# Router logits summed in PSUM, routing weights transposed block by block, low weight halves formed earlier, and unread matmuls placed in seven waits

### What is the reference?

```python
def layernorm(x):                        # over the last axis, eps 1e-5, no scale or shift
    return (x - mean(x)) / sqrt(var(x) + 1e-5)

def ffn(h, router_w, router_b, w1, b1, w2, b2):        # h is 2048 x 128, 16 experts of width 256
    probs = softmax(h @ router_w + router_b)           # 2048 x 16
    topw, topi = top_k(probs, 4)
    c = one_hot(topi) * (topw / sum(topw)), summed     # 2048 x 16, four non-zero in each row
    return sum over e of (gelu(h @ w1[e] + b1[e]) @ w2[e] + b2[e]) * c[:, e]

def attention(h, wq, wk, wv, wo_w, wo_b):              # 16 heads of 8, rotary q and k, softmax over 2048 keys
    ...

x = x + 0.5 * ffn(layernorm(x), ...)
x = x + attention(layernorm(x), ...)
x = x + 0.5 * ffn(layernorm(x), ...)                   # the same weights as the first
```

### What was edited?

- The router's logits are summed in one PSUM bank by four products of 16 output rows, where two products of 32 rows were added by VectorE later. The selection reads the logits out of PSUM. In the second feed-forward, the logits of block 3 have a bank of their own.
- Block 0's routing weights are transposed alone, into `aux`; those of blocks 1 to 3 are transposed in the first three units of block 0. `copy_c2T` and `copy_cT` become separate copies.
- First feed-forward: each pair of `residue` products (which form the low halves of three weight chunks in PSUM) comes before a unit's `mids`, and ScalarE copies the first two low halves ahead of the `exp`.
- Second feed-forward: the projection comes ahead of the logits of block 0, VectorE adds the attention output ahead of `h_low(2)`, the `exp` table is loaded early by a one-column activation, selection is divided into `choose`, `rank`, `chosen` and `weigh` in a new order, and block 3's `weigh` follows the first gate.
- Unread products: 8 in place of two times 6 in the second routing; 3 in each feed-forward before the first spread; 3 in each of three waits at the end of the first feed-forward; 4 before the first scores and 3 in each of the first three half-steps of attention; 3 in one half-step of its last group. Attention's `keep_busy` has the identity as its stationary operand.

The diff, with unchanged lines mostly left out:

```diff
@@ -159,13 +159,14 @@
...
         rden = sb("rden", [P, TPB, HG])
-        lT = yl[0:2 * E, :]
+        lT = yl[0:E, :]
         cT = yl[2 * E:3 * E, :]
...
         acc, aux = pb("acc", [P, BLK]), pb("aux", [P, BLK])
-        c2_banks = (cb[:, 0, :], cb[:, 1, :], acc[:], aux[:])
+        logit = acc[:, 0:NT * E].rearrange("p (t e) -> p t e", e=E)
+        logit_last = mid[:, NB - 1, 0:NT * E].rearrange("p (t e) -> p t e", e=E)
@@ -198,6 +199,7 @@
...
         PART_OF_BLOCK = [0] * NB if first else [0] * LAST + [1]
+        LOGIT = (logit, logit_last)
         s_dve = sem("dve_chain")
@@ -210,7 +212,8 @@
...
         SLOTS = 4
-        UNREAD = 6
+        UNREAD = 8
+        AT_END = 3
         EARLY, EARLY_TILES = 1, slice(0, (NB - 1) * TPB)
@@ -337,8 +340,8 @@
...
                 act.wait_ge(s_lt, b + 1)
-                nc.scalar.activation(lT[:, b * BLK:(b + 1) * BLK], cb[0:2 * E, b % 2, :],
-                                     ACT.Identity, bias=rb[0:2 * E, 0:1]).then_inc(s_ltc, 1)
+                nc.scalar.activation(lT[:, b * BLK:(b + 1) * BLK], cb[0:E, b % 2, :],
+                                     ACT.Identity, bias=rb[0:E, 0:1]).then_inc(s_ltc, 1)
@@ -356,24 +359,27 @@
...
                     split_high(c, m)
+                copy_low(0)
+                copy_low(1)
                 exponential(0)
+                for n in range(2, len(LOW_BY_PE)):
+                    copy_low(n)
             else:
...
                 copy_h_high(2)
-                for b in range(LAST):
-                    copy_logits(b)
+                copy_logits(0)
+                copy_logits(1)
                 act.wait_ge(s_var, 1)
                 deviation(nc, ln, PARTS[1], s_sqrt)
+                copy_logits(2)
+                nc.scalar.activation(warm[:], ident[:, 0:1], ACT.Exp)
+                copy_h_high(LAST)
                 exponential(0)
-                copy_h_high(LAST)
                 copy_logits(LAST)
                 exponential(1)
-            if first:
-                for n in range(len(LOW_BY_PE)):
-                    copy_low(n)
@@ -386,8 +392,10 @@
...
                 act.wait_ge(s_ctp, b + 1)
-                nc.scalar.copy(cT[:, b * BLK:(b + 1) * BLK], c2_banks[b][2 * E:3 * E, :]).then_inc(s_cT, 1)
-                nc.scalar.copy(c2T[:, b * BLK:(b + 1) * BLK], c2_banks[b]).then_inc(s_c2T, 1)
+                nc.scalar.copy(c2T[:, b * BLK:(b + 1) * BLK], aux[:]).then_inc(s_c2T, 1)
+
+            def copy_cT(b):
+                nc.scalar.copy(cT[:, b * BLK:(b + 1) * BLK], aux[2 * E:3 * E, :]).then_inc(s_cT, 1)
@@ -396,8 +404,9 @@
...
                 if isinstance(b, int) and b == 0:
-                    if u + 2 < NB:
-                        copy_c2T(u + 2)
+                    if u + 1 < NB:
+                        copy_c2T(u + 1)
+                        copy_cT(u + 1)
                     if u == TURN - 1:
@@ -409,9 +418,9 @@
...
             gelu(0, 0)
+            copy_c2T(0)
             gelu(0, 1)
-            copy_c2T(0)
-            copy_c2T(1)
+            copy_cT(0)
             blocks_loop(act, step)
@@ -469,8 +478,8 @@
...
                 h_low(1)
+                add_attention()
                 h_low(2)
-                add_attention()
                 dve.wait_ge(s_sqrt, 1)
@@ -480,29 +489,30 @@
...
                 ts = PARTS[part]
-                n = ts.stop - ts.start
                 dve.wait_ge(s_lg, part + 1)
-                ch.link(nc.vector.tensor_reduce(lg[:, ts, :], acc[:, ts.start * 2 * E:ts.stop * 2 * E].rearrange(
-                    "p (t s e) -> p t e s", s=2, e=E), AX_X, ALU.add))
                 for t in range(ts.start, ts.stop):
-                    last = nc.vector.max(top8[:, t, :], lg[:, t, :])
+                    last = nc.vector.max(top8[:, t, :], LOGIT[part][:, t, :])
                 ch.link(last)
-                nc.vector.tensor_tensor(ct[:, ts, :], lg[:, ts, :], top8[:, ts, 0:1].to_broadcast([P, n, E]),
+                nc.vector.tensor_tensor(ct[:, ts, :], LOGIT[part][:, ts, :],
+                                        top8[:, ts, 0:1].to_broadcast([P, ts.stop - ts.start, E]),
                                         ALU.subtract).then_inc(s_lm, 1)
-            def chosen(part):
+            def rank(part):
...
                 thr = top8[:, ts, TOPK - 1:TOPK].to_broadcast([P, n, E])
-                nc.vector.tensor_tensor(gt[:, ts, :], lg[:, ts, :], thr, ALU.is_gt)
-                ch.link(nc.vector.tensor_tensor(eq[:, ts, :], lg[:, ts, :], thr, ALU.is_equal))
+                nc.vector.tensor_tensor(gt[:, ts, :], LOGIT[part][:, ts, :], thr, ALU.is_gt)
+                ch.link(nc.vector.tensor_tensor(eq[:, ts, :], LOGIT[part][:, ts, :], thr, ALU.is_equal))
                 nc.vector.tensor_tensor_scan(cs[:, ts, :].rearrange(flat), first_e[:, ts, :].rearrange(flat),
...
                                                        op0=ALU.add, op1=ALU.add))
+
+            def chosen(part):
+                ts = PARTS[part]
                 ch.link(nc.vector.scalar_tensor_tensor(out=eq[:, ts, :], in0=lg[:, ts, :], scalar=0.0, in1=eq[:, ts, :],
@@ -522,15 +532,16 @@
...
             choose(0)
-            chosen(0)
             if not first:
                 h_low(LAST)
+            rank(0)
+            if not first:
                 choose(1)
+            chosen(0)
             weigh(0)
             if not first:
+                rank(1)
                 chosen(1)
-                weigh(1)
-
             dve.sem_inc(s_glo, SLOTS)
@@ -587,6 +598,8 @@
...
             gate(0, 0)
+            if not first:
+                weigh(1)
             blocks_loop(dve, step)
@@ -612,18 +625,20 @@
...
             def logits(b):
-                pe.wait_ge(s_hl, b + 1)
+                pe.wait_ge(s_hh, b + 1)
                 if b >= 2:
                     pe.wait_ge(s_ltc, b - 1)
-                s = slice(b * BLK, (b + 1) * BLK)
-                nc.tensor.matmul(cb[:, b % 2, :], rw2[:], hh[:, s], start=True, stop=False)
-                nc.tensor.matmul(cb[:, b % 2, :], rw2[:], hl[:, s], start=False, stop=True).then_inc(s_lt, 1)
+                s, out = slice(b * BLK, (b + 1) * BLK), cb[0:E, b % 2, :]
+                nc.tensor.matmul(out, rw2[:, 0:E], hh[:, s], start=True, stop=False)
+                nc.tensor.matmul(out, rw2[:, E:2 * E], hh[:, s], start=False, stop=False)
+                pe.wait_ge(s_hl, b + 1)
+                nc.tensor.matmul(out, rw2[:, 0:E], hl[:, s], start=False, stop=False)
+                nc.tensor.matmul(out, rw2[:, E:2 * E], hl[:, s], start=False, stop=True).then_inc(s_lt, 1)
...
                 for t in range(b * TPB, (b + 1) * TPB):
-                    last = nc.tensor.transpose(acc[:, t * 2 * E:(t + 1) * 2 * E], lT[:, t * P:(t + 1) * P],
-                                               ident[0:2 * E, 0:2 * E])
+                    last = nc.tensor.transpose(LOGIT[PART_OF_BLOCK[b]][:, t, :], lT[:, t * P:(t + 1) * P], ident[0:E, 0:E])
                 if (b + 1) * TPB in (part.stop for part in PARTS):
@@ -647,12 +662,12 @@
...
                 transpose_block(nc, mid[:, LAST, :], o_all, LAST, ident, s_ot)
-                logits(0)
+                transpose_h(2)
                 pe.wait_ge(s_oc, 1)
...
                 mm.then_inc(s_pr, 1)
-                transpose_h(2)
+                logits(0)
                 logits(1)
@@ -695,33 +710,37 @@
...
-            def keep_busy(bank):
-
-                for _ in range(UNREAD):
+            def keep_busy(bank, n=UNREAD):
+
+                for _ in range(n):
                     nc.tensor.matmul(bank, w1h[:, 0:P], w1h[:, 0:BLK], start=True, stop=True)
+            def transpose_weights(b):
+                pe.wait_ge(s_c2, PART_OF_BLOCK[b] + 1)
+                if b:
+                    pe.wait_ge(s_c2T, b)
+                    pe.wait_ge(s_cT, b)
+                for t in range(TPB):
+                    mm = nc.tensor.transpose(aux[:, t * P:(t + 1) * P], c2[:, b * TPB + t, :], ident[:])
+                mm.then_inc(s_ctp, 1)
+
             for u in range(3):
+                if first:
+                    residue(2 * u)
+                    residue(2 * u + 1)
                 mids(0, u)
-            if not first:
-                keep_busy(cb[:, 1, :])
+            if first:
+                pe.wait_ge(s_wlo_act, len(LOW_BY_PE))
+            else:
                 transpose_h(LAST)
...
                 logits_to_tokens(LAST)
-                keep_busy(mid[:, LAST, :])
-                pe.wait_ge(s_lm, 2)
-            if first:
-                pe.wait_ge(s_ltc, NB)
-                for n in range(len(LOW_BY_PE)):
-                    residue(n)
-                pe.wait_ge(s_wlo_act, len(LOW_BY_PE))
-            for b in range(NB):
-                pe.wait_ge(s_c2, PART_OF_BLOCK[b] + 1)
-                for t in range(TPB):
-                    mm = nc.tensor.transpose(c2_banks[b][:, t * P:(t + 1) * P], c2[:, b * TPB + t, :], ident[:])
-                mm.then_inc(s_ctp, 1)
```

(37 more changed lines are left out.)

### What did one profiled run look like?

One profiled execution on the slowest core, in us unless ns is written; L12 is line 12 of the kernel. 1 busy time (PEld: TensorE's weight loads), 2 busy tenths in 40 slices (PEclk: granted clock), 3 DMA queues, 4 the chain that ended last, 5 costly groups with the idle time before them and its releaser, 6 DMA issues. The chain is left out here.

```text
span 1119.0 us, 22942 instructions
## 1 busy us (share of the span) xinstructions
PE 1081.0 (97%) x8259; PEld 600.3 (54%) x8259; DVE 1007.1 (90%) x1411; ACT 926.8 (83%) x1663; POOL 49.1 (4%) x37
## 2 busy tenths in 40 slices
PE   8899999989999999999999999999999979999998
PEld 4687777844443344334434443444333447787876
DVE  6699898979899999999999999999995468988987
ACT  5788888842599999999999999999998748888886
POOL 5200000025100000000000000000000000000000
PEclk9899999999899999999999999999999999999999
DMA  8123322457100000000000000000000002233331
GB/s 214 35 94 93 92 88 84 151 185 243 66 11 1 11 11 11 2 11 11 11 2 11 11 11 2 11 11 2 1 2 1 1 1 62 95 100 98 94 98 53
DMA packets 38046, 58.51 MB, mean 52 GB/s; under 512 B 3808, under 2 KB 13152, under 8 KB 37920
## 3 DMA queue, kind: packets, MB, share of 16 engines
q1 hardware_dynamic: 37040, 56.05, 16.3%
q0 software_dynamic: 240, 0.79, 0.2%
q10 hardware_dynamic: 672, 0.42, 0.1%
HBM read 49.64 MB, written 9.70 MB: 53 GB/s over the span
## 5 line engine op out<-in xcount | busy, mean ns | idle before, releaser
L1095 DVE TENSOR_REDUCE at_mpart<-at_ring_ps 128x2 f32<-128x1024 f32 x512 | 583.0, 1217 | 7.2 <-PE at_ring_ps L1249 5.6
L1079 ACT ACTIVATE stage<-at_st_ps 128x512 f32<-128x512 f32 x1024 | 546.2, 597 | 44.2 <-PE at_st_ps L1273 28.0
L1283 PE MATMUL at_acc_ps<-stage,at_v 128*9 128x256 f32 x4096 | 319.6, 384 | 7.0 <-ACT at_acc_s L1013 7.0
L1273 PE MATMUL at_st_ps<-qm,kr 32*128 32x512 f32 x1024 | 325.7, 498 | 0.0
L1273 PEld LDWEIGHTS at_st_ps<-qm,kr 32*128 32x128 f32 x1024 | 159.3, 182 | 211.2 <-ACT stage L1079 147.3
L1249 PE MATMUL at_ring_ps<-kr,qm 32*128 32x512 f32 x1024 | 257.6, 499 | 1.5 <-DVE at_mpart L1095 1.5
L384 ACT ACTIVATE f_g<-f_mid_ps,b 128x512 f32<-128x512 f32 x256 | 176.7, 691 | 58.6 <-PE f_mid_ps L688 58.5
L547 DVE TENSOR_TENSOR f_gc<-f_g,f_c_all 128x512 f32<-128x512 f32 x236 | 163.3, 692 | 30.5 <-ACT f_g L384 15.2
L558 DVE TENSOR_TENSOR f_gl<-f_gc,f_gh 128x512 fp32r<-128x512 f32 x256 | 175.5, 685 | 0.4
L397 ACT CAST f_gh<-f_gc 128x512 fp32r<-128x512 f32 x256 | 156.2, 610 | 1.2 <-DVE f_gc L547 1.2
L1283 PEld LDWEIGHTS at_acc_ps<-stage,at_v 128*9 128x9 f32 x4096 | 61.5, 88 | 134.1 <-issue 71.8
(11 more groups left out here) (188 smaller groups left out, 576.9 us busy)
## 6 DMA issues: line engine op xcount, KB each, us to landing
f_c_all<-c_scratch SPq DMA_DIRECT2D x118, 256.0 KB, 3.1
stage<-in_w SPq DMA_DIRECT2D x8, 512.0 KB, 8.1
kr<-k_scratch SPq DMA_DIRECT2D x16, 256.0 KB, 4.1
qm<-q_scratch SPq DMA_DIRECT2D x16, 256.0 KB, 2.6
stage<-in_rope SPq DMA_DIRECT2D x4, 512.0 KB, 7.2
k_scratch<-stage SPq DMA_DIRECT2D x6, 256.0 KB, 2.9
q_scratch<-at_by_gpsimd_hi SPq DMA_DIRECT2D x6, 256.0 KB, 3.3
x_tok<-in_x SPq DMA_DIRECT2D x4, 256.0 KB, 6.3
```

Of the source, the lines that this page charges most:

```text
L1079: nc.scalar.activation(probs[:, 2 * (T % DEEP) + head // 2, head % 2 * BLK:(head % 2 + 1) * BLK], st_ps[:, n % SCORES, :], ACT.Exp, scale= ...
L1095: nc.vector.tensor_reduce(part[:, 2 * pair:2 * pair + 2, t, c], ring[:, bank], AX_X, ALU.max).then_inc(s_red, 1)
L1273: nc.tensor.matmul(st_ps[:, n % SCORES, :], kr[rows, g, s * P:(s + 1) * P], qm[g][rows, :], start=True, stop=True).then_inc(s_st, 1)
L1283: mm = nc.tensor.matmul(acc[QUAD * h:QUAD * h + VW, at:at + HALF], v[:, s, g * HG + h, :], probs[:, 2 * ((G * STEPS + s) % DEEP) + h // 2, ...
```

### How long did it take before?

| | us |
|---|---|
| median of 3 runs | 1120.23 (1116.69 to 1120.94) |
| profiled execution | 1120.93, span 1119.0 |
| TensorE busy | 1081.0 (97%) |
| VectorE busy | 1007.1 (90%) |
| ScalarE busy | 926.8 (83%) |
| granted TensorE clock, mean of the span | 0.985 of full speed |

### What happened to the run time?

Change in run time: -0.31%.

| | before | after |
|---|---|---|
| median, 20 runs each | 1118.69 us | 1115.55 us |
| profiled execution (span) | 1120.93 (1119.0) us | 1116.16 (1114.2) us |
| mean granted TensorE clock in it | 0.985 | 0.997 |

The ratio of after to before is 0.9969, with a 95% interval of 0.9959 to 0.998: the change saves 3.1 us, about a third of what was forecast. The kernel before spreads widely: its runs here lie between 1113.85 and 1121.06 us, with one of 4990.61 aside, and the execution that was profiled is one of the slowest. The runs of after lie between 1114.68 and 1117.06 us.

What follows compares the result with a forecast made beforehand. Steady work was taken to bound nearly all the span: TensorE products in the feed-forwards, VectorE row maxima in attention. Gains at five short places summed to 10.5 us, taken as 9, giving 1111 us, range 1105 to 1117.

Steps and rivals of the forecast that it cites:

- the price of the routing work that was moved into the first units: First units of both feed-forwards: moved transposes and copies give back about 1.5 us, and 1.7 with block 3's weight wait.
- the few tenths: Beginning of attention: deduction from the 2.5 us gain for the unread products added there.
- The first routing: Before and in the first feed-forward's first units: earlier first gate and steadier clock, less moved work, gain 3.5 us.
- The early part: First feed-forward: earlier low halves, no reduction, one block transposed and one copy bring the first gate from 39.47 near 35.5.
- the amount given back: First feed-forward's first units: transposes and copies moved there give back about 1.5 us.
- the clock, from which another 1 us was expected: First feed-forward's routing: a TensorE clock that stays up is worth about 1 us.
- The second routing: Second feed-forward: first gate about 3.5 us earlier, less 1.7 for moved transposes, copies and block 3's weight wait: 1.8 us.
- The end of the first feed-forward: Where attention begins at clock 0.54 while its projections feed VectorE: three fills should hold the clock, gaining 1.5 us.
- The last group of attention: Attention's final stretch, clock at 0.50 and ScalarE busy 0.58 of 2.00 us: gain counted as 1.2 us.
- The start of attention: 10.70 us at 0.52, VectorE bounding and busy 8.23: full clock returns 2.5 us, less a few tenths for added products.

Runs made afterwards that it cites:

- spread and released: Changed kernel with blocks 1 to 3 transposed in units 0, 2, 4, copies a unit later, block 3's logits bank freed at last read: 1113.17 us.

### Why was the prediction wrong?

The main cause of the measured outcome: the change gains through the unread matmuls that keep TensorE's clock up outside the routings, and nearly through them alone. With these products as the only change the kernel took 1116.27 us, against 1115.55 for the whole change and 1118.7 to 1119.4 for the kernel before. The forecast was 1111 us and a gain of 9 us; the time lies in the stated range of 1105 to 1117, but the gain was 3.1 us, about a third. What failed is the price of the routing work that was moved into the first units: forecast to give back 1.5 and 1.7 us, it gave back 2.4 and 4.6, and so nearly all that the earlier gates had won. The forecast's terms (3.5, 1.5, 2.5, 1.2 and 1.8) add up to its 10.5 us only with the start of attention in full, without the few tenths that it had taken off there; and its 1111 counts from 1120.2, a median of three runs, where twenty runs had 1118.69.

**The first routing, forecast to gain 3.5 us: it gained 0.85 in the trace.** With the routing as before the change and only the unread products of attention and of the end of the first feed-forward added, this stretch gained 0.63 us too (the start of a kernel varies by that much), so the new order is worth some 0.2 to 0.3 us here. The early part was nearly right: the first gate was put near 35.5 us and came at 36.20. What failed is the amount given back, put at 1.5 us: it was 2.4 (the first gate 3.27 us earlier, the 13th unit 0.85), and the clock, from which another 1 us was expected, did stay up in that trace without making the stretch from gate to 13th unit shorter (24.33 us against 21.91 before). The give-back was put down as a lump, without following what stands behind the moved work in each engine's order: in the timeline the Gelu that VectorE needs stands behind two copies on ScalarE, which stand behind transposes on TensorE, which stand behind a wait. VectorE idled 3.13 us there. VectorE then makes up some of it (its gates then come 1.2 us apart, where steady units take 1.4), but TensorE, which sets that 1.40, doesn't: from the first gate to the 13th unit it idled 3.4 us, where the kernel before had it busy throughout, in part at half clock. One link was not in the forecast at all: a low half on VectorE took 1.99 us in place of 0.69, while a subtraction on GpSimd that also reads SBUF ran from 36.64 to 39.02. The Trainium skill, page "SBUF — State Buffer", section "SBUF: two separate sides", says that such a VectorE instruction with two SBUF operands and GpSimd share a port pair that one of them holds for a whole instruction; the trace agrees, as the low half ended at 39.56, 0.54 us after the subtraction. Before the change the first low half began at 40.84, after that subtraction had ended (40.71), and took 0.69 us; the earlier gate brought the two together. No run tried this link apart.

**The second routing, forecast to gain 1.8 us: it gained nothing (-0.10).** The first gate was put 3.5 us earlier and came 4.5 earlier, relative to the end of attention (9.35 less 4.88), so the early part was better than forecast. All of it was given back, where 1.7 us had been allowed. VectorE's waits for Gelus in the 23 us after the first gate rose from 3.1 to 7.3 us; with all blocks' weights transposed ahead again they were 3.1, the section gained 3.63 us and the kernel took 1113.51 us, 2.0 less than the whole change (this also takes away the bank wait below). The second link was a bank: block 3's logits had been moved to the bank that unit 0's fourth group of first-layer products writes, and TensorE, which had to wait for block 3's complete weights, idled 1.46 us. Released at the last read of the logits, with everything else unchanged, the section gained 2.50 us at a clock of 1.00, and the kernel took 1114.70 us, 0.85 less than the whole change. The third part is the clock of that one execution, 0.51 for 7 us behind the wait. In the execution of the kernel without the four products ahead of attention's scores, which has the same routing and the same wait (1.68 us), the clock there was 0.99, and the 13th unit came 24.45 us after the first gate in place of 26.02. So of the 4.6 us given back (26.02 against 21.46 before the change) about 1.6 were the half clock, 1.0 the bank (24.45 against 23.46 with the early release), and 2.0, what is left, the order and length of the moved transposes and copies. The first of these is no loss of most runs: the twelve runs of the whole change at a mean clock of 1.000 had a median of 1115.3 us, the eight at 0.997 to 0.998 one of 1116.1.

**The end of the first feed-forward, forecast 1.5 us: 1.73 in the trace. The last group of attention, forecast 1.2: 1.03** (the 965th `exp` came 3.84 us earlier than in the kernel before, the 991st, past that stretch, 4.87). Both mechanisms and sizes were right: the clock went from about 0.5 to 1.00 at both.

**The start of attention, forecast "2.5, less a few tenths": 1.47.** The clock did stay at 1.00. The term that was too small is the price of the fills: the four products ahead of the first scores also stand ahead of row-maximum products, and VectorE, which bounds the phase, idled 1.39 us before its reduction at 287.91. They can't just be left out: without them VectorE idled 0.21 us there, but the clock fell at 289 us and the kernel took 1117.48 us. And full clock didn't return the whole difference: with it VectorE was still busy only 10.02 of the 10.70 us from 293.3 on.

**The clock in one profile was taken for the clock of every run.** The profiled execution of before took 1120.93 us, at a mean clock of 0.985. The 35 runs of before taken later lie at 0.974 to 0.989, and their median is 1119.1 us; the two fastest, 1113.92 and 1113.99 us at 0.989, were faster than any run of after. So the trace pair shows 4.8 us and the medians 3.1. A gain worked out from low-clock stretches in one trace counts only for runs that have those stretches. The Trainium skill, page "TensorE: Matmul & The Clock Gate", Part 1, says that the moment at which the clock rises varies from run to run of the same kernel; the traces here agree, as the same 24 unread products at the kernel's start took between 12.08 and 13.48 us in eight executions. In the middle of the kernel it is no steadier: the same attention code had a granted clock of 1.00 over 290 to 304 us in the kernel after and 0.52 over 290 to 297 in the one with all weights transposed ahead, and that one stretch cost 3.1 us.

### What carries over to other kernels?

Work moved from ahead of a loop into its first iterations is to be priced by the queue that it enters, not by its length: list for each engine what stands behind it, in order, up to the busiest engine, and keep the transposes one iteration ahead of the copies that read them (in the traces here that order took 1.4 to 1.9 us off the stretch from first gate to 13th unit; alone it left the median at 1115.48 us, together with the early release it took it to 1113.17). Release a bank by its last read, not by the completion of what was computed from it. Before a gain is taken from low-clock stretches, compare the mean clock of many runs, and put unread matmuls only where they don't stand ahead of products that the bounding engine waits for.

### What was unexpected in the hardware's behaviour?

- A first feed-forward with the same work took 2.57 us longer to its 13th unit in one execution than in another: 1.4 us because the 24 unread products at its start took 13.48 in place of 12.08 us and the first transposes stand behind them, the rest with a stretch at 0.57 over 25 to 29 us.
- A wait of TensorE of 1.5 to 1.7 us for the same bank was followed by 7 us at 0.51 in one execution and by a clock of 0.99 and 1.00 in two others.
- Fills that hold the clock in one kernel don't in another: the start of attention, with the same 13 unread products, ran at 1.00 in the traces of four kernels and at 0.52 for 7 us in those of two others (all weights transposed ahead; spread and released), with VectorE busy 4.57 and 4.43 of 7.00 us. Why was not settled; these are single traces.
- The unread products narrowed the spread. With them as the only change twelve runs lay between 1115.56 and 1117.47 us, and with the whole change twenty between 1114.68 and 1117.06, of which the twelve at a mean clock of 1.000 took 1114.68 to 1115.71 and the eight at 0.997 to 0.998 took 1115.97 to 1117.06.
